# Query products on VectorE, a new prologue and order of gates, and expert layers without weaving

## What was changed

- The weighing and scaling of query groups 0 to 11 go from GpSimd to VectorE, where those of groups 12 to 15 were already. The sum over each head comes directly behind the weighing; clipping and inverse stand with the scaling, behind the query of a slot.
- The moments of the normalization (eight small operations a group) go from VectorE to GpSimd.
- At the start, the key and query weights are loaded from ScalarE's queue, and x of group 1 behind the other first loads. TensorE waits for GpSimd's constants at the first sum, not before the first keys. The order of the first splits changes.
- Gates of units 0 to 6 are found behind the query of a slot; those of the last unit, its ranks, slots and sends come one slot earlier, and with them the table of blocks.
- In the last sequence the second pair of tiles of a group has an output bank of its own.
- The first-layer weights of a block are stored, loaded and waited for in two halves, the first ahead of the rows. On TensorE both halves of block b's first layer come one behind the other, then the turning of the next rows, then both halves of block b-1's second layer.

```diff
-    w1_dram = nc.dram_tensor("w1_split", (E, P, HALVES, 2, F), F32, kind="Internal").ap()
+    w1_dram = nc.dram_tensor("w1_split", (E, FU, P, HALVES, 2, BLOCK), F32, kind="Internal").ap()
     pairs_dram = nc.dram_tensor("rows_by_expert", (E * REGION, ROW), F32, kind="Internal").ap()
...
         f = ExitStack()
-        w1b = sb(f, "w1b", [P, 2, HALVES, 2, F], F32R)
+        w1b = sb(f, "w1b", [P, 2, FU, HALVES, 2, BLOCK], F32R)
         xg = sb(f, "xg", [P, 2, SUB, ROW])
...
+        def out_bank(g, pair):
+            if g >= GROUPS - GB and pair == 1:
+                return ps_q[:, :].rearrange("p (a c) -> p a c", c=C)
+            return ps_o[:, :, :]
         def query_row(i):
...
             load_x(0)
-            load_x(1)
-            sp.dma_start(staged[:, :, 0:C], rows(wk)).then_inc(proj_raw, 16)
             sp.dma_start(staged[:, :, C:KG], rows(wg)).then_inc(proj_raw, 16)
-            sp.dma_start(staged[:, :, KG:KG + C], rows(wq)).then_inc(proj_raw, 16)
             sp.dma_start(bias_row[:, 0:C], broadcast(bk)).then_inc(biases_in, 16)
...
             sp.dma_start(bo_raw[:, :], bo.rearrange("(a n) -> a n", a=1).to_broadcast([2, C])).then_inc(bo_in, 16)
+            load_x(1)
             load_x(2)
...
-            def load_w1(b, k):
-                e = sp.value_load(expert_of[0:1, bass.ds(b, 1)], min_val=0, max_val=E - 1)
-                wait(sp, h_ready, FU * (b - 1))
-                sp.dma_start(w1b[:, k % 2].bitcast(F32), w1_dram[bass.ds(e, 1)].rearrange("a p h i f -> (a p) h i f")
-                             ).then_inc(w1_in[k % 2], 16)
+            def load_w1(b, k, u, e):
+                wait(sp, h_ready, FU * (b - 2) + u + 1)
+                sp.dma_start(w1b[:, k % 2, u].bitcast(F32), w1_dram[bass.ds(e, 1), u].rearrange("a p h i f -> (a p) h i f")
+                             ).then_inc(w1_in[k % 2][u], 16)
...
                 for k in range(count):
-                    load_rows(STEP * p + k, k)
-                    load_w1(STEP * p + k, k)
+                    b = STEP * p + k
+                    e = sp.value_load(expert_of[0:1, bass.ds(b, 1)], min_val=0, max_val=E - 1)
+                    load_w1(b, k, 0, e)
+                    load_rows(b, k)
+                    load_w1(b, k, 1, e)
...
+            M_STEPS = 5
             def inverse_deviation(n):
...
                 k = n % 2
+                mean, spread = stats[:, k, :, 1::3], stats[:, k, :, 2::3]
+                pool.wait_ge(stats_ready, TILES * (n + 1))
+                pool.tensor_tensor(msum[:, :], mean[:, :, 0], mean[:, :, 1], ALU.add).then_inc(m_step, 1)
+                pool.tensor_tensor(mdiff[:, :], mean[:, :, 0], mean[:, :, 1], ALU.subtract).then_inc(m_step, 1)
+                pool.tensor_tensor(qsum[:, :], spread[:, :, 0], spread[:, :, 1], ALU.add).then_inc(m_step, 1)
+                pool.wait_ge(m_step, M_STEPS * n + 2)
+                pool.tensor_scalar(mdiff[:, :], mdiff[:, :], 0.5, None, ALU.mult).then_inc(m_step, 1)
+                pool.wait_ge(m_step, M_STEPS * n + 3)
+                pool.tensor_scalar(qsum[:, :], qsum[:, :], 1.0 / C, EPS, ALU.mult, ALU.add).then_inc(m_step, 1)
+                pool.tensor_scalar(minus_mean[:, k], msum[:, :], -0.5, None, ALU.mult).then_inc(mean_ready, 1)
+                pool.wait_ge(m_step, M_STEPS * (n + 1))
+                pool.tensor_tensor(msq[:, :], mdiff[:, :], mdiff[:, :], ALU.mult).then_inc(squared, 1)
+                pool.wait_ge(squared, n + 1)
+                pool.tensor_tensor(var_eps[:, :], msq[:, :], qsum[:, :], ALU.add).then_inc(var_ready, 1)
                 pool.wait_ge(var_ready, n + 1)
...
-            def weigh(g):
-                pool.wait_ge(q_ready, TILES * (g + 1))
-                ...
-            def scale(g):
-                pool.wait_ge(den_inverted, g + 1)
-                by_dim = qf[:, g % QRING].rearrange("p t (h d) -> p t h d", d=D)
-                pool.tensor_tensor(by_dim, by_dim, inv[:, :, :].unsqueeze(3).to_broadcast([P, TILES, HEADS, D]),
-                                   ALU.mult).then_inc(q_scaled, 1)
...
                     inverse_deviation(at // TILES + 2)
-                g = attention(at, WEIGH)
-                if g is not None and g < GROUPS - GB:
-                    weigh(g)
-                g = attention(at, SCALE)
-                if g is not None and g < GROUPS - GB:
-                    scale(g)
                 w, u = unit(at)
...
                     name_tokens(w)
-                if w is not None and u >= 3:
+                if w == UNITS - 1:
+                    if 2 <= u:
+                        send(w, u - 2, 6)
+                elif w is not None and u >= 3:
                     send(w, u - 3, 6)
-                elif 0 <= at // UT - 2 < UNITS and u == 0:
+                if 0 <= at // UT - 2 < UNITS - 1 and u == 0:
                     send(at // UT - 2, 5, 6)
...
+            act.dma_start(staged[:, :, 0:C], rows(wk)).then_inc(proj_raw, 16)
+            act.dma_start(staged[:, :, KG:KG + C], rows(wq)).then_inc(proj_raw, 16)
             load_ffn(0)
...
             normalize(0, 2)
+            leading_xn(0)
             act.wait_ge(proj_made, 1)
...
             nc.scalar.copy(bo_both[:, :], bo_raw[:, :]).then_inc(bo_hi, 1)
-            leading_xn(0)
             normalize(1, 0)
...
                     leading_q(g)
-                if w is not None and u == 1:
+                if w is not None and u == (1 if w < UNITS - 1 else 0):
                     gate_exp(w)
...
         def _(dve):
-            M_STEPS = 5
             def tile_stats(n, tiles):
...
                 dve.wait_ge(x_in[n % 2], 16 * (n // 2 + 1))
+                wait(dve, var_ready, n - 1)
                 for t in tiles:
-                    nc.vector.bn_stats(out=stats[:, t, :], in_=xt[:, n % 2, t, :]).then_inc(stats_ready, 1)
-            def moments(n):
-                ...
+                    nc.vector.bn_stats(out=stats[:, n % 2, t, :], in_=xt[:, n % 2, t, :]).then_inc(stats_ready, 1)
...
-            def denominators(g):
-                dve.wait_ge(q_weighed, g + 1)
-                wait(dve, den_clipped, g)
-                nc.vector.tensor_reduce(out=den[:, :, :], in_=weighed[:, :, :].rearrange("p t (h d) -> p t h d", d=D),
-                                        axis=AX.X, op=ALU.add).then_inc(den_summed, 1)
-                dve.wait_ge(den_summed, g + 1)
-                nc.vector.tensor_scalar(den[:, :, :], den[:, :, :], DEN_MIN, None, ALU.max).then_inc(den_clipped, 1)
-                dve.wait_ge(den_clipped, g + 1)
-                wait(dve, q_scaled, g)
-                nc.vector.reciprocal(inv[:, :, :], den[:, :, :]).then_inc(den_inverted, 1)
...
             def weigh(g):
...
                                         ALU.mult).then_inc(q_weighed, 1)
+                dve.wait_ge(q_weighed, g + 1)
+                wait(dve, den_inverted, g)
+                nc.vector.tensor_reduce(out=den[:, :, :], in_=weighed[:, :, :].rearrange("p t (h d) -> p t h d", d=D),
+                                        axis=AX.X, op=ALU.add).then_inc(den_summed, 1)
+            def invert(g):
+                dve.wait_ge(den_summed, g + 1)
+                nc.vector.tensor_scalar(den[:, :, :], den[:, :, :], DEN_MIN, None, ALU.max).then_inc(den_clipped, 1)
+                dve.wait_ge(den_clipped, g + 1)
+                wait(dve, q_scaled, g)
+                nc.vector.reciprocal(inv[:, :, :], den[:, :, :]).then_inc(den_inverted, 1)
...
-            def first_moments(n):
-                tile_stats(n, range(TILES))
-                moments(n)
-            first_moments(0)
+                part = xr[:, g % 2, 2 * pair:2 * pair + 2]
+                nc.vector.tensor_tensor(part, out_bank(g, pair), part, ALU.add).then_inc(o_added, 1)
+            tile_stats(0, range(TILES))
             dve.wait_ge(proj_raw, 48)
...
                                     ALU.add).then_inc(proj_made, 1)
-            first_moments(1)
+            rest_of_xn(0)
             dve.wait_ge(proj_hi, 1)
             nc.vector.tensor_tensor(wkq[:, LO], staged, wkq[:, HI].bitcast(F32), ALU.subtract).then_inc(proj_split, 1)
-            rest_of_xn(0)
+            tile_stats(1, range(TILES))
             dve.wait_ge(bo_hi, 1)
...
             tile_stats(2, range(TILES - 1))
-            dve.wait_ge(route_consts, ROUTE_CONSTS)
...
                     add_attention(g, 1)
-                if w is not None and u == 3:
+                if w is not None and u == (3 if w < UNITS - 1 else 2):
                     slots(w)
...
                         tables()
+                if w == UNITS - 1 and u == 0:
+                    top_values(w)
+                    top_experts(w)
+                    choose(w)
                 if s is not None and v == 7:
                     mask_kv(s)
-                g = attention(at, SCALE)
-                if g is not None:
-                    denominators(g)
                 if at < TT:
...
```

(87 more changed lines are left out.)

12 lines of the change are left out of this document (removed).

## The program it belongs to

```python
def attention(x, Wq, bq, Wk, bk, Wv, bv, Wo, bo):      # x: (4, 2048, 256), 16 heads of 16
    q = elu(x @ Wq.T + bq) + 1.0                       # (B, T, H, D)
    k = elu(x @ Wk.T + bk) + 1.0
    v = x @ Wv.T + bv
    kv = einsum('bthd,bthe->bhde', k, v)
    denom = einsum('bthd,bhd->bth', q, k.sum(axis=1))
    num = einsum('bthd,bhde->bthe', q, kv)
    out = num / clip(denom, 1e-06, None)[..., None]
    return out @ Wo.T + bo

def experts(x, Wg, W1, W2):                            # 8 experts, 256 -> 512 -> 256, top 2
    probs = softmax(x @ Wg)
    topw, topi = top_k(probs, 2)
    topw = topw / sum(topw)
    combine = sum(one_hot(topi, 8) * topw[..., None], axis=1)
    y = einsum('enf,efd->end', relu(einsum('nd,edf->enf', x, W1)), W2)
    return einsum('ne,end->nd', combine, y)

xn = layernorm(x)
out = x + attention(xn, ...) + experts(xn, ...)        # all float32
```

## Baseline

| What | Value |
|---|---|
| Median time of three runs | 933.17 us |
| Time of the profiled execution | 932.0 us |
| Its span in the profile | 930.3 us |
| PE busy | 777.7 us (84%) |
| DVE busy | 455.8 us (49%) |
| ACT busy | 373.9 us (40%) |
| POOL busy | 441.5 us (47%) |
| From 60 to 360 us: PE, DVE, ACT, POOL busy | 234.81, 204.23, 143.95, 190.26 us |
| From 460 to 925 us: PE, DVE, ACT, POOL busy | 442.67, 168.18, 185.57, 219.95 us |
| Granted TensorE clock, 60 to 360, 360 to 455, 460 to 925 us | 0.88, 0.66, 0.99 |
| DMA share, 60 to 360, 460 to 925 us | 0.46, 0.89 |

### Its profile

How to read it: one execution, slowest core, us unless ns; L and a number is a source line. 1 busy time by engine, 2 the same in 40 slices (tenths; PEclk the granted TensorE clock), 3 DMA queues, 4 the chain that set the end, 5 groups by cost and what they waited for, 6 DMA issues and landing times.

```text
span 930.3 us, 18655 instructions
## 1 busy us (share of the span) xinstructions
PE 777.7 (84%) x5580; PEld 722.6 (78%) x5581; DVE 455.8 (49%) x1233; ACT 373.9 (40%) x858; POOL 441.5 (47%) x380
## 2 busy tenths in 40 slices
PE   2878568887888795577599999999999999999992
PEld 1767457676777583456499999999998999999992
DVE  4677386767676656654143343333433333333330
ACT  3776455344544440000044444434433433434440
POOL 3137767373657364700025364554535463544544
PEclk8999789798979887776599999999999999999997
DMA  4346435353535242422479899898989998998983
GB/s 150 122 150 202 151 127 197 117 184 115 201 120 187 90 172 69 147 82 91 149 243 259 257 254 253 228 258 232 255 251 227 261 256 224 264 254 228 268 203 40
DMA packets 65488, 175.31 MB, mean 188 GB/s; under 512 B 8994, under 2 KB 32548, under 8 KB 56356
## 3 DMA queue, kind: packets, MB, share of 16 engines
q1 hardware_dynamic: 31620, 128.68, 40.3%
q0 software_dynamic: 27168, 37.70, 21.5%
q10 hardware_dynamic: 6656, 8.39, 3.0%
HBM read 120.28 MB, written 54.46 MB: 188 GB/s over the span
## 4 chain that ended last, share of the span: by engine, by line
PE 54%; DMA 13%; DVE 12%; issue 7%; ACT 6%; POOL 4%; POOLq 1%; SPq 0%; ACTq 0%; DVEq 0%
PE ps_h L1079 17%; PE ps_y L1079 15%; DMA w1b<-w_split 8%; PE ps_o L1079 8%; DMA out<-ys,token_u 4%; POOL rows_by_expert L505 3%; PE ps_x L1235 3%; PE ps_q L1079 3%; PE ps_o L1175 2%; PE ps_g L1118 2%; ACT xa L571 2%; PE ps_k L1079 2%; DVE qs L877 2%; PE ps_t L1090 1%; DVE xr L883 1%
## 5 line engine op out<-in xcount | busy, mean ns | idle before, releaser
L542 POOL DMA_INDIRECT out<-ys,token_u x142 | 221.5, 1560 | 309.3 <-ACT ys L693 144.7
L1079 PE MATMUL ps_h<-xgs,w1b 128*128 128x256 f32 x1704 | 233.4, 286 | 13.0 <-DMA w1b<-w_split 11.1
L1079 PE MATMUL ps_y<-w2s,hts 128*128 x1704 | 227.1, 282 | 0.1
L1079 PEld LDWEIGHTS ps_h<-xgs,w1b 128*128 128x128 f32 x1704 | 212.0, 190 | 16.7 <-issue 10.1
L1079 PEld LDWEIGHTS ps_y<-w2s,hts 128*128 128x128 f32 x1704 | 213.5, 188 | 0.3 <-issue 0.3
L1055 DVE SCALAR_TENSOR_TENSOR hts<-ps_h,hts 128x512 fp32r<-128x512 f32 x142 | 98.2, 692 | 153.7 <-ACT hts L687 153.7
L505 POOL DMA_INDIRECT rows_by_expert<-xa,slot_u x124 | 123.4, 995 | 91.8 <-DVE slot_u L831 58.4
L687 ACT ACTIVATE hts<-ps_h 128x512 fp32r<-128x512 f32 x142 | 85.0, 598 | 118.3 <-PE ps_h L1079 118.3
L1079 PE MATMUL ps_k<-wkq,xns 128*128 128x264 f32 x384 | 69.7, 319 | 50.4 <-DVE kf L756 32.9
L1079 PEld LDWEIGHTS ps_k<-wkq,xns 128*128 128x128 f32 x384 | 56.2, 200 | 64.6 <-DVE kf L756 40.7
L1050 DVE TENSOR_TENSOR xgs<-ps_x,xgs 128x512 fp32r<-128x512 f32 x71 | 49.1, 692 | 86.2 <-ACT xgs L682 86.2
(11 more groups left out here) (152 smaller groups left out, 812.9 us busy)
## 6 DMA issues: line engine op xcount, KB each, us to landing
w1b<-w_split SPq DMA_DIRECT2D x71, 1024.0 KB, 6.7
xg<-rows_by_expert SPq DMA_DIRECT2D x71, 266.0 KB, 5.0
xt<-in_L_attn_x SPq DMA_DIRECT2D x16, 512.0 KB, 3.6
wraw<-in_L_ffn_W ACTq DMA_DIRECT2D x32, 256.0 KB, 3.7
w_split<-w1p SPq DMA_DIRECT2D x16, 512.0 KB, 3.5
xr<-in_L_attn_x SPq DMA_DIRECT2D x16, 512.0 KB, 4.4
out<-xr SPq DMA_DIRECT2D x16, 512.0 KB, 2.6
out<-ys,token_u POOLq DMA_INDIRECT x142, 5.7
```

The lines of the kernel that those rows point to most:

```text
L542: pool.indirect_dma_start(out_tokens, bass.IndirectOffsetOnAxis(ap=token_u[:, k, s:s + 1], axis=0), ys[:, k, s], None, compute_op=ALU.add) ...
L1079: ins = nc.tensor.matmul(out, stationary(s_), moving(m_), start=first and i == 0, stop=last and i == len(PASSES) - 1)
```

## Expected

The prediction took TensorE as the limit in the expert stage and VectorE's preparation as setting the start. It summed 933.2 - 3 - 5 - 6 = 919, said 920 us, with a range of 907 to 936.

## Timing with the edit

Run time went down by 3.7%.

The changed kernel takes 897.71 us (895.97 to 898.55, four runs), against 932.87 us for the kernel before (927.03 to 935.87, four runs): 35 us less, a ratio of 0.9628 with a 95% interval of 0.9578 to 0.9678. The forecast of 920 us, with a range of 907 to 936, missed it on the fast side.

What follows compares the result with a forecast made beforehand.

Steps and rivals of the forecast that it cites:

- The walk over the keys: First to last key: 2.4 us of new VectorE work a group, 29 us in all, counted as no cost and no gain.
- VectorE's added work is hidden: Attention stage: the 29 us stand behind a slot's query, while TensorE and ScalarE make the next key; no cost.
- The strongest way to the other side: Key and query wait for VectorE in every slot: all 29 us on the path, 948 us; chance of slower 0.20.
- The start: Before the first keys: later wait for GpSimd's constants and earlier weights let VectorE's preparation set the start; 3 us off.
- Behind the last key: After the last key: second output bank and earlier last gate shorten TensorE's waits; 4 and 1 us, 5 us off.
- the second output bank: Behind the last key: removes TensorE's mid-group wait from the last four groups and some starts of a pair; 4 us.
- the earlier last gate: Behind the last key: finding the last gate earlier gives 1 us more.
- The expert stage: Experts: loads by halves, asked for earlier, remove most of TensorE's 11.1 us of first-layer weight waits; 6 us off.
- The three stretches: The start, behind the last key and the expert stage: 3, 5 and 6 us taken off.

## Looking back

### Why the prediction was wrong

**The walk over the keys, counted as no cost and no gain: wrong, and the main cause of the miss.** The forecast weighed 29 us of new VectorE work against places where it would be hidden, and never asked what GpSimd's products did to VectorE while they ran. From the first key to the last the kernel took 321.7 us before and 301.4 after: 20.3 of the 33.6 us between the two traces. While GpSimd weighed or scaled a group of queries (1.9 to 2.4 us each), VectorE's operations with two inputs in SBUF, and some small ones with one, stood still. An addition on 128x8 elements took 4.35 us where it takes 0.15, and the comparison of gates up to 4.97 us where it takes 0.22. These stood in front of the query, so TensorE waited 21.1 us for queries. With the weighing and scaling moved to VectorE alone, and all else as before, the keys took 300.9 us and the kernel 909.76 (ratio 0.9781 to its kernel before, of 930.24 us); the addition and the comparison took 0.15 and 0.22 us every time. About half of these 20 us is TensorE standing less (63.1 to 52.9 us). The other half is that the same products took less, 259.0 to 248.4 us, while the mean granted clock was 0.92 instead of 0.89. The gates and denominators moved behind the query, alone, do nearly the same, 302.6 us and 911.34 us (0.9807), because then the gates no longer meet the products. The two are remedies for one loss and don't add up. The changed kernel with these products back on GpSimd took 902.35 us, 5 more than the 897.71 with them on VectorE, with overlapping intervals. The changed kernel with spare products of the same size on GpSimd, which no other work needs, took 906.59 us.

What the forecast read was right in size: 1.22 us on VectorE for 2.36 on GpSimd. It took each duration as a property of the operation. The rows that would have told it are the ones whose highest duration is over twenty times the lowest: the addition (151 to 4348 ns) and the comparison (210 to 4965 ns).

The Trainium skill, in "SBUF — State Buffer", section "Who interferes with whom", states that a VectorE instruction with two SBUF inputs contends with a GpSimd instruction that reads SBUF, that one with at most one SBUF input outside the two-port modes does not, and that whoever issues first blocks the other. The traces agree: the key operation, which reads PSUM and SBUF, stayed at 409 to 426 ns and the reduction at 1203 to 1210; spare products on GpSimd took 2.92 us instead of 1.9 where VectorE had started first. The same section names tensor_scalar among the operations that can take the interfaces that the two engines share; the addition of 4.35 us is one.

**VectorE's added work is hidden: held.** The strongest way to the other side, 948 us with all of the new work on the path, didn't come. With it moved alone, TensorE's waits for keys were 33.2 us against 32.9 before, and those for queries 12.5 against 21.1.

**The start, forecast 3 us: 1.6 us.** The forecast had VectorE's preparation set the start. TensorE's first key products did come 6.9 us earlier (15.54 for 22.47), but VectorE's first key only 1.6 (23.53 for 25.10). The rows of group 1 were now the last to be ready: their input is loaded later, VectorE takes their statistics behind the splits, and GpSimd's moments and power end at 20.1. ScalarE's program has them ahead of the first key. The wait was passed on, not removed.

**Behind the last key, forecast 5 us: 2.3 us.** The forecast gave 4 us to the second output bank and 1 us to the earlier last gate. The bank for the second pair did remove the wait for an addition. TensorE's waits for additions in this stretch fell from 13.2 to 1.9 us. But the sum over heads, 1.22 us a group, moved ahead of the split of the queries, which is on the chain there; the groups came every 12.8 us instead of 11.8. In all TensorE stood 7.7 us less (44.1 to 36.4), and its products took 5.4 us more (69.1 to 74.5) at a mean granted clock of 0.65 instead of 0.68. With weighing and scaling on VectorE alone, and neither the second bank nor the earlier last gate, the stretch took 105.9 us, against 113.2 before and 110.9 in the changed kernel. So that move alone gives 7.3 us here, and the changed kernel, with the rest added, is 5.0 behind it. Which of the other changes costs this was not tried by a run.

**The expert stage, forecast 6 us: 9.1 us.** The forecast took most of the waits for first-layer weights away, by loads in halves that are asked for earlier. TensorE did stop waiting for weights (11.1 us in 12 waits before, none after; 2.0 us of waits for rows are new). From its first product of the experts to its last the stage took 452.5 us before and 443.4 after. The term was under-sized, and its reason only half right. With the weights loaded at the old time and the new order kept, the stage took 442.2 us and the kernel 894.36; with the early loads and the woven order it took 446.8 us and the kernel 900.35. Three traces each of the old and the changed stage spread from 452.5 to 456.0 and from 443.4 to 446.4 us, so either step alone gives nearly all of the gain. What the new order changes is that 9.3 us instead of 7.8 lie between the end of a first layer and the next use of its weight buffer, and loads of the kernel before landed in 6.7 us at the median and 8.7 at most. Without waits a block takes 6.14 us in either order (645.92 to 652.06 before, 647.20 to 653.33 after, within 0.01), so no product got faster. The busy time of the first layer's products, 233.4 us before and 214.4 after, misleads here: records of neighbouring products overlap, an overlap between two layers is counted on both sides, and the woven order has more changes between layers (with it and the early loads the sum is 232.4).

**The sum.** The three stretches from which the forecast took something off gave 13.0 us for 14 forecast. As none of the three was right by itself (1.6 for 3, 2.3 for 5, 9.1 for 6), that is luck. The miss of the total is the walk over the keys.

### What to carry to other kernels

Before work is moved between GpSimd and VectorE, compare lowest and highest durations of VectorE's small operations, and look at what GpSimd ran in the long ones. Standstill is shown as busy time, so an engine that is given products can end up less busy: with 29 us of weighing and scaling moved, and nothing else, VectorE's busy time went from 455.8 to 452.8 us. Where an ordering and a placement both look like the cause, run each alone: here each gave 19 to 20 us and both together about 20 in the keys, so that the sum of single gains would have promised twice what there was. The same held for the loads and the order in the expert stage. And where two orders of work are compared between marks, both marks must have the same work between them: the last product of a first layer comes half a second layer earlier in the new order, and by that mark the stage would have gained 10.2 us instead of 9.1.

### What the runs showed of the hardware

- One VectorE instruction can wait through two GpSimd products in a row: the addition took 4.35 us beside 1.94 and 2.34 us with a small copy between them. The comparison of 4.97 us did the same beside 1.95 and 2.34 us. It began some 0.4 us before the first of them, while GpSimd issued a scatter; why it was held already then isn't shown. With the products gone from GpSimd and the scatters still there, no such comparison took over 0.23 us.
- What the standstill cost TensorE didn't all show as waits. With it gone, the walk over the keys took 20.8 us less, of which 10.2 were idle time of TensorE; the other 10.6 were busy time of the same 1573 products, while the mean granted clock rose from 0.89 to 0.92.
- Smaller packets cost nothing that these runs can show. The first-layer weights went from 1 MB loads to two of 512 KB, and the queue's packets from 31620 to 47700 for the same 128 MB. In kernels with 31620 packets the queue's share of 16 engines' span comes to 6000 to 6050 us of engine time (40.3% of 930.3 us, 41.6% of 902.7 and of 909.3). With 47700 packets and the loads at the old time it is 6040 us (42.3% of 891.8). In the changed kernel, with the loads earlier, it is 6310 us (44.0% of 896.7), so the excess goes with the time of the loads and not with the number of packets.
